# A three-block transformer on one core: a reordered attention slot and a modulation with the conditioning stationary

## What was changed

In attention the four scores of a slot are issued one or two at a time between the two halves of the row scores, the weighing stands in one piece at the end of the slot and works on the tile of two slots before (one before), the exponentials have three buffers in place of two, and ScalarE copies a pair's result ahead of the exponentials of a slot. The split of the maxima into two parts moves from VectorE to GpSimd (the sign moves into the keys' constant rows), and a phase has 77 slots in place of 76. In the modulation the condition is stationary, 32 columns of it with all but two zero, against 288 columns of weights, three of the six parts side by side in column groups of TensorE; the bias is one more row of the product. ScalarE copies the two rows of each part to SBUF, and small products with the identity turn them into columns, or spread them over the partitions for the gates. The single loads of the bias fall away, and `x` is loaded after the first block's weights.

```diff
...
@@ modulation
+                        for l in range(3):
+                            pe.wait_ge(ada_in[l].sem, ada_in[l].at(16 * 4))
+                            for sixes in ((0, 3, 2), (1, 4, 5)):
+                                for kt in range(3):
+                                    for six in sixes:
+                                        i, r = place(six)
+                                        K = KBIAS[kt]
+                                        mm = pe.matmul(ada_ps[i][r:r + 32, 0:C], sT[0:K, kt, :],
+                                                       wa[0:K, l, kt, six * C:six * C + C], start=kt == 0, stop=kt == 2)
+                                mm.then_inc(ada_ready.sem, 1)
+                            pe.wait_ge(ada_taken.sem, ada_taken.at(2 * l + 2))
...
+                            for ki, six in enumerate((0, 1, 3, 4)):
+                                i, q = place(six)
+                                for s in range(3):
+                                    for r in range(3 if s == 2 else 1):
+                                        n = R if s == 2 else P
+                                        mm = pe.matmul(col_ps[q // 32][R * r:R * r + n, ki, s, 0:B],
+                                                       ada[q:q + B, l % 2, i, s * P:s * P + n],
+                                                       ident[q:q + B, q:q + B], start=True, stop=True)
+                            mm.then_inc(cols_ready.sem, 1)
...
+                                for b in range(B):
+                                    mm = pe.matmul(gate_ps[:, 2 * gi + b, 0:C],
+                                                   ident[q:q + B, q + b:q + b + 1].broadcast_to([B, P]),
+                                                   ada[q:q + B, l % 2, i, :], start=True, stop=True)
+                            mm.then_inc(gates_ready.sem, 1)
...
-                            for ki, six in enumerate((0, 1, 3, 4)):
...
-                                        for kt in range(3):
-                                            K = KROWS[kt]
-                                            pe.matmul(col_ps[R * r:R * r + n, l, ki, s, 0:B],
-                                                      wa[0:K, l, kt, six * C + s * P:six * C + s * P + n],
-                                                      sT[0:K, kt, :], start=kt == 0, stop=kt == 2)
...
-                                        mm = pe.matmul(gate_ps[:, n, 0:C], sTb[0:K, kt, b, :],
-                                                       wa[0:K, l, kt, six * C:six * C + C],
-                                                       start=kt == 0, stop=kt == 2)
...
@@ qkv_phase
-                        pool.memset(stack[:, :, 1, :, KD:KA].bitcast(F32), 1.0).then_inc(pool_done.sem, 1)
+                        pool.memset(stack[:, :, 1, :, KD:KA].bitcast(F32), -1.0).then_inc(pool_done.sem, 1)
@@ attention_phase
-                pr = sb(f"pr{l}{b}", [P, 2, 4, 512], ctx=ctx)
+                pr = sb(f"pr{l}{b}", [P, 3, 4, 512], ctx=ctx)
...
-                SLOTS = ROWS + BEHIND + 1
+                WEIGH_LAG = 2
+                SLOTS = ROWS + BEHIND + WEIGH_LAG
...
-                            c, v = s - BEHIND, s - BEHIND - 1
+                            c, v = s - BEHIND, s - BEHIND - WEIGH_LAG
                             if 0 <= c < ROWS:
-                                scores(pe, c, 0)
+                                score(pe, c, 0)
+                                score(pe, c, 1)
                             if s < ROWS:
-                                rows(pe, s, 0)
+                                rows(pe, s, 0, 0)
+                            if 0 <= c < ROWS:
+                                score(pe, c, 2)
+                            if s < ROWS:
+                                rows(pe, s, 1, 1)
+                            if 0 <= c < ROWS:
+                                score(pe, c, 3)
                             if 0 <= v < ROWS:
                                 weigh(pe, v)
-                            if 0 <= c < ROWS:
-                                scores(pe, c, 1)
-                            if s < ROWS:
-                                rows(pe, s, 1)
...
-                                link(dve.tensor_reduce(nm[:, :, :], mx[:, p % 2, :, :, :], AX_X, ALU.max), 1)
-                                link(dve.tensor_scalar(mp[:, :, 0, :], nm[:, :, :], -1.0, None, ALU.mult), 2)
-                                link(dve.scalar_tensor_tensor(mp[:, :, 1, :], nm[:, :, :], -1.0,
-                                                              mp[:, :, 0, :].bitcast(F32), ALU.mult, ALU.subtract), 3)
+                                dve.tensor_reduce(nm[:, :, :], mx[:, p % 2, :, :, :], AX_X, ALU.max).then_inc(max_found.sem, 1)
...
+                        def max_parts(p):
+                            pool.wait_ge(max_found.sem, max_found.at(p + 1))
+                            if p > 0:
+                                pool.wait_ge(col_free.sem, col_free.at(turn_entry(p - 1) + 1))
+                            pool.tensor_copy(mp[:, :, 0, :], nm[:, :, :]).then_inc(max_step.sem, 1)
+                            pool.wait_ge(max_step.sem, max_step.at(2 * p + 1))
+                            pool.tensor_tensor(mp[:, :, 1, :], nm[:, :, :], mp[:, :, 0, :].bitcast(F32), ALU.subtract
+                                               ).then_inc(max_step.sem, 1)
...
```

More of the change, by code:

```diff
@@ L94, in build @@
         w_loaded = signal("w_loaded")
-        biases_in = signal("biases_in")
+        ada_ready = signal("ada_ready")
+        ada_taken = signal("ada_taken")
+        cols_ready = signal("cols_ready")
+        gates_ready = signal("gates_ready")
+        gate_taken = signal("gate_taken")
+        modc_taken = signal("modc_taken")
         x_loaded = signal("x_loaded")
@@ L141, in build @@
         max_step = signal("max_step")
+        max_found = signal("max_found")
         mm_done = signal("mm_done")
@@ L185, in modulation, with place @@
                 condT = sb("condT", [P, 3, B], ctx=ctx)
[L186 to L190, removed]
+                sT = sb("sT", [P, 3, 32], ctx=ctx)
+                ada = sb("ada", [P, 2, 2, C], ctx=ctx)
+                ada_ps = [bank(f"ada_ps{i}", ctx) for i in range(2)]
+                col_ps = [bank(f"col_ps{i}", ctx, (P, 4, 3, 8)) for i in range(2)]
                 gate_ps = bank("gate_ps", ctx, (P, 4, 512))
                 KROWS = (P, P, R)
-                BIASES = 3 * (2 + 4 * 5)
+                KBIAS = (P, P, R + 1)
+                SIXES = {0: (0, 0), 3: (0, 32), 2: (0, 64), 1: (1, 0), 4: (1, 32), 5: (1, 64)}
+                def place(six):
+                    return SIXES[six]
                 with nc.Block() as block:
@@ L196, in _ @@
                     def _(sp):
-                        def load(dst, src):
-                            sp.dma_start(dst, src).then_inc(biases_in.sem, 16)
                         for s in range(3):
@@ L207, in _ @@
                         for l in range(3):
-                            wd, bd = w["ada_w"][l], w["ada_b"][l]
                             for s in range(3):
-                                sp.dma_start(wa[0:KROWS[s], l, s, :], wd[s * P:s * P + KROWS[s], :]
+                                sp.dma_start(wa[0:KROWS[s], l, s, :], w["ada_w"][l][s * P:s * P + KROWS[s], :]
                                              ).then_inc(ada_in[l].sem, 16)
[L212 to L216, removed]
-                            for ki, six in enumerate((0, 1, 3, 4)):
[L218 to L223, removed]
@@ L225, in _ @@
-                        sp.dma_start(x[:, :, :], x_in.rearrange("b (t p) c -> p (b t) c", p=P)).then_inc(x_loaded.sem, 16)
-                        mem.load_qkv(sp)
[L229 to L235, removed]
+                            sp.dma_start(wa[R:R + 1, l, 2, :], w["ada_b"][l].rearrange("(o c) -> o c", o=1)
+                                         ).then_inc(ada_in[l].sem, 16)
@@ L237, in _ @@
+                            if l == 0:
+                                sp.dma_start(x[:, :, :], x_in.rearrange("b (t p) c -> p (b t) c", p=P)).then_inc(x_loaded.sem, 16)
+                        mem.load_qkv(sp)
                     @block.gpsimd
                     def _(pool):
+                        pool.memset(sT[:, :, :], 0.0).then_inc(pool_done.sem, 1)
+                        pool.wait_ge(pool_done.sem, pool_done.at(1))
+                        pool.memset(sT[R:R + 1, 2, 0:B], 1.0).then_inc(pool_done.sem, 1)
@@ L239, in _ @@
+                        pool.wait_ge(pool_done.sem, pool_done.at(2))
                         pool.memset(modc[:, :, :, :, :], 0.0).then_inc(pool_done.sem, 1)
-                        pool.wait_ge(pool_done.sem, pool_done.at(1))
+                        pool.wait_ge(pool_done.sem, pool_done.at(3))
                         for ki in (1, 3):
@@ L246, in _ @@
                     def _(pe):
-                        pe.wait_ge(dve_done.sem, dve_done.at(3))
```

(110 more changed lines are left out.)

5 lines of the change are left out of this document (1 added, 4 removed).

## The computation

```python
ada = silu(c) @ W_ada + b_ada                      # per batch entry: 6 x 288 numbers
sh_a, sc_a, g_a, sh_m, sc_m, g_m = split(ada, 6)
h = layernorm(x) * (1 + sc_a) + sh_a
q, k, v = split_heads(h @ W_qkv + b_qkv)           # 16 heads of 18 channels
attn = softmax(q @ k.T / sqrt(18))                 # 1024 x 1024 per head
x = x + g_a * ((attn @ v) @ W_proj + b_proj)
h = layernorm(x) * (1 + sc_m) + sh_m
x = x + g_m * (gelu(h @ W_1 + b_1) @ W_2 + b_2)
```

## Baseline

| | before |
|---|---|
| median of 3 runs | 3284.51 us (3257.46 to 3294.22) |
| profiled execution: its time, its span | 3292.27 us, 3290.5 us |
| mean granted TensorE clock | 0.911 |
| busy: PE, PEld | 2641.3 us (80%), 1715.5 us (52%) |
| busy: DVE, ACT, POOL | 1997.2 us (61%), 1271.1 us (39%), 131.2 us (4%) |
| row maxima, L1202 (DVE) | 912.7 us, mean 1221 ns |
| exponentials, L1177 (ACT) | 804.3 us, mean 602 ns, 336.9 us idle before them |
| scores, L1134 (PE) | 533.6 us, 96.5 us idle before them, released by ACT |
| row scores, L1114 (PE) | 461.3 us, 54.2 us idle before them |
| weighing, L1144 (PE) | 422.2 us, 22.5 us idle before it |

### Its profile

One profiled execution on the slowest core, in us unless ns is written; L12 is line 12 of the kernel. 1 busy time (PEld: TensorE's weight loads), 2 busy tenths in 40 slices (PEclk: granted clock), 3 DMA queues, 4 the chain that ended last, 5 costly groups with the idle time before them and its releaser, 6 DMA issues. The chain is left out here.

```text
span 3290.5 us, 44819 instructions
## 1 busy us (share of the span) xinstructions
PE 2641.3 (80%) x15882; PEld 1715.5 (52%) x15882; DVE 1997.2 (61%) x3975; ACT 1271.1 (39%) x2634; POOL 131.2 (4%) x200
## 2 busy tenths in 40 slices
PE   7576758977896797897789659889896897789678
PEld 5434544326333695333533359889895333533368
DVE  0346757845883745883688264554557883788274
ACT  0000024763574313575367321111114574467331
POOL 0000000001000001000100000000001000100000
PEclk9999998998898798899899769999997898799779
DMA  4200000000001000000000110100000000000100
GB/s 129 61 0 1 0 9 1 12 18 1 5 12 42 9 15 9 1 15 15 1 5 15 47 37 0 37 19 17 1 1 23 5 12 15 1 5 15 47 1 29
DMA packets 55407, 56.54 MB, mean 17 GB/s; under 512 B 29446, under 2 KB 44760, under 8 KB 54954
## 3 DMA queue, kind: packets, MB, share of 16 engines
q1 hardware_dynamic: 55244, 54.39, 5.9%
HBM read 50.38 MB, written 2.75 MB: 16 GB/s over the span
## 5 line engine op out<-in xcount | busy, mean ns | idle before, releaser
L1202 DVE TENSOR_REDUCE mx<-row_ps 128x2 f32<-128x1024 f32 x768 | 912.7, 1221 | 179.1 <-PE row_ps L1114 177.6
L1177 ACT ACTIVATE pr<-cps 128x512 f32<-128x512 f32 x1536 | 804.3, 602 | 336.9 <-PE cps L1134 335.2
L1134 PE MATMUL cps<-qs,ks 56*128 56x512 f32 x1536 | 533.6, 482 | 96.5 <-ACT pr L1177 96.5
L1134 PEld LDWEIGHTS cps<-qs,ks 56*128 56x128 f32 x1536 | 214.9, 189 | 603.3 <-ACT pr L1177 572.6
L1114 PE MATMUL row_ps<-ks,qs 54*128 54x512 f32 x1536 | 461.3, 484 | 54.2 <-DVE mx L1202 48.6
L1144 PE MATMUL o_ps<-pr,val 128*32 128x512 f32 x3072 | 422.2, 622 | 22.5 <-ACT o_sb L1183 15.5
L1429 ACT ACTIVATE g<-up 128x512 f32<-128x512 f32 (+1 forms) x240 | 133.3, 555 | 557.5 <-PE up L779 550.5
L777 PE MATMUL up<-hh,w1h 128*128 (+1 forms) x864 | 250.6, 290 | 66.3 <-DVE w L706 66.3
L1452 PE MATMUL dn<-w2h,gh 128*128 128x288 f32 x864 | 255.4, 296 | 0.0
L1453 PE MATMUL dn<-w2l,gh 128*128 128x288 f32 x864 | 255.0, 295 | 0.0
L1454 PE MATMUL dn<-w2h,gl 128*128 128x288 f32 x864 | 254.2, 294 | 0.0
(11 more groups left out here) (249 smaller groups left out, 3362.9 us busy)
## 6 DMA issues: line engine op xcount, KB each, us to landing
inv_b<-inv_d SPq DMA_DIRECT2D x192, 64.0 KB, 2.0
w2r<-in_fc_w SPq DMA_DIRECT2D x6, 1296.0 KB
w1r<-in_fc_w SPq DMA_DIRECT2D x12, 576.0 KB
wa<-in_ada_w SPq DMA_DIRECT2D x6, 864.0 KB, 9.4
wv<-in_rot_W SPq DMA_DIRECT2D x3, 1536.0 KB
sums<-o_sb SPq DMA_DIRECT2D x192, 2.0 KB, 1.7
wqr<-in_qkv_w SPq DMA_DIRECT2D x6, 432.0 KB
w1r<-in_fc_w SPq DMA_DIRECT2D x18, 144.0 KB
```

The lines of the kernel that those rows point to most:

```text
L1134: pe.matmul(col_ps[n % 3][:, :], ks[r:r + KA, p, kt * P:kt * P + P], qs[r:r + KA, p, qh * 512:qh * 512 + 512], start=True, stop=True).then ...
L1177: act.activation(pr[:, c % 2, e, :], col_ps[n % 3][:, :], ACT.Exp).then_inc(col_free.sem, 1)
L1202: dve.tensor_reduce(mx[:, p % 2, :, t, half], row_ps[half][:, :, :], AX_X, ALU.max).then_inc(rowmax.sem, 1)
```

## Forecast, written ahead of the run

TensorE was taken to set the pace in steady attention, ScalarE once the row maxima run out. From 3284.5 us, 87 (waits), 21 (ends) and 55 (modulation), together 163, gave 3122, stated as 3125, range 3080 to 3190.

## Timing with the edit

Change in run time: -3.8%.

The changed kernel takes 3158.93 us (median of 4 runs, 3130.47 to 3169.22), the kernel before beside it 3281.55 us: a ratio of 0.9624, 95% interval 0.9553 to 0.9695. A second measurement of both gave 3143.5 us against 3282.3 us, 138.8 us less, a ratio of 0.959 (0.9558 to 0.9622). The profiled execution took 3130.47 us, at a span of 3128.7 us; the mean granted TensorE clock is 0.873, where before it was 0.911.

The account below looks back on a forecast made before the run.

Parts of the forecast that it names:

- The waits in steady attention: Steady attention slots: scores spread over the slot and a lagging weighing remove waits of 0.23 and 0.33 us, 87 us in all.
- The lag: Steady attention: weighing two slots behind lets the pair's copy go by, removing a 0.33 us wait per pair.
- The split: Split of the row maxima on POOL (GpSimd) in attention: has most of a slot to finish and should cost nothing.
- The modulation: Modulation ahead of everything: fewer products, 17 us a layer, 51 in all, ending near 70 us, 55 us less.
- The ends of the phases: Eleven slots per phase after the row maxima: ScalarE's 2.06 us, say 2.15, bounds them; 3.5 us a phase, 21 saved.
- the way to the other side: Half clock in a third of 320 overlapped slots: 280 us lost, about 3400 us; slower by over 1%: 0.03.

## Looking back

### Why the prediction was right in the main and short in one term

The main cause of the measured 122.6 us (138.8 in a second measurement): the modulation became 57.5 us shorter, and the new order of TensorE's products in an attention slot (the stretch from one weighing to the next) took out the waits for ScalarE, 80 us in six phases. Against that, in the traces at hand, the slots behind a phase's last row maximum, its end, paid more where the granted clock fell to half: about 10.8 us an end in place of 6.5.

- **The waits in steady attention.** The prediction was that spreading the scores over the slot removes a 0.23 us wait per slot and a 0.33 us wait per pair, 2.2 us a pair and 87 us in all. Measured: a pair fell from 23.64 to 21.56 us, 2.08 us; the stretch with row scores fell by 13.4 us a phase, 80 in all. With only the old order of products put back into the changed kernel a pair took 23.64 us again, with both waits, and the kernel 3219.6 us against 3143.5. So the mechanism is shown, and it needs the order. That the sum came so near is in part luck: a 0.23 us wait taken out made a slot 0.18 us shorter (2.84 to 2.66), and the slot in which the maxima are turned gave 0.45 (3.33 to 2.88), for which the sum had no term beyond the wait.
- **The lag, the third buffer, the early copy, the split on GpSimd.** The prediction gave the lag a part (the copy "has gone by"); with the lag, the buffer and the early copy kept but the old order of products, the wait for the copy was there, 0.33 us. Whether the order would do without them was not run. The split was forecast to cost nothing on GpSimd; the slot with the turn took 2.88 us with it there, and 2.88 with it put back on VectorE.
- **The modulation.** Forecast 17 us a block and 55 us less; measured 15.7 us and 57.5 us, and with this part alone changed the kernel took 3226.6 us against 3271.6, its stage being 57.0 us shorter. The total was right by errors that met: each of these products is two instructions in the trace, so 18 wide ones at 0.58 us an instruction would have been 20.9 us, not 10.4; but the three column groups overlap, and the 36 instructions took 6.43 us, 0.18 each. The 20 small products and 4 wide ones behind them, forecast at 5.3 us, took 4.66 + 4.20 = 8.9. The Trainium skill (TensorEngine Tiling (Array Packing), Theoretical Speedup) gives up to four times for a stationary side of 32 columns; the trace, with three groups in use, has 0.58 / 0.18 = 3.2, a rough figure, since the two numbers come from two different streams of products. Both kernels paid the half clock's price here: a 288-column product of the modulation took 687 ns in either (medians), and a 288-column product of the projection behind attention took 684 ns where the granted clock was 0.50 and 402 where it was 1.00.
- **The ends of the phases: the step that failed.** The prediction took the slots after the last row scores to become bound by ScalarE's 2.06 us once the scores stood ahead of the weighing, 3.5 us a phase and 21 in all. At the full clock such a slot took 2.66 us, as before, and an end 41.7 to 42.0 us where it had been 41.9 to 42.8. (The 20.54 us from copy to copy that the prediction divided by eight were seven slots of 2.67, one weighing, and 0.8 us in front of the first; so 2.57 was no slot's time.) Three banks hold three scores; with row scores gone, the fourth waits 0.51 us for its bank, the weighing of 1.06 us stands behind it, and ScalarE idles 0.60 us until the next score has come through. With the weighing put one score earlier in these slots alone, the wait moved to the third score and the slot took 2.61 us: four exponentials, 2.06 us, and 0.55 idle. So in either place ScalarE's time is not the bound: the weighing blocks TensorE, and three banks do not cover it. That a fourth bank would was not run.
- **The clock in the ends.** The prediction named the half clock (0.50 of full, 1.2 GHz) as the way to the other side, but in the overlapped slots. There the clock did not fall: in the trace of the changed kernel it was 0.50 for the first 2 to 6 us of a phase's overlapped slots, left over from the stretch before, and then 1.00, with TensorE busy for 118.15 of 120 us in one phase. It fell in the ends, where TensorE waits in each slot. In four traces with the new order (the changed kernel twice, once with the old modulation, once with the split on VectorE) the clock fell while slots were still running in 11 of 24 ends; a slot then took 4.13 us, and the end 47.3 to 55.1 us in place of 41.8. In three traces with the old order (the kernel before, the new modulation alone, the old order put back) it did so in 7 of 18, and the end took 46.9 to 49.9 us. The two shares do not differ by more than so few ends allow; the price does, and with it the moment of the fall: 9 to 12 us behind the last row maximum in nine of the 11 (22 in two), 16 to 22 us in the seven. The surplus over the undisturbed end, summed per trace and averaged, is 30 us with the new order and 15 with the old: about 15 us given back. 57.5 + 80.4 - 15 = 123 us. This sum is an estimate that rests on seven traces of different kernels, in which the surplus runs from 11.5 to 54 us with the new order; that it meets the first measurement's 122.6 us to the microsecond is luck, and the second measurement had 138.8. That the long ends make up the difference between executions is seen when the changed kernel was run again: its span of 3134.3 us is 3117 (the first trace without its long end) plus the surplus of its two long ends, 16.9 us. What makes the clock fall in one end and not in the next, with the same instructions, stays open, and so does why it fell earlier with the new order.
- **The rotation.** In the first trace of the changed kernel 42 of the rotation's 48 products of 512 columns took 592 ns, the full clock's time, in place of 1057, which made that stage 20.4 us shorter than in the one trace of the kernel before. All six traces with the new modulation have some such products (8 to 43 of 48), the two with the old one none. Still this is probably a small part of the gain: seven executions of the kernel before fall into two groups, four of 3261 to 3272 us at a mean clock of 0.877 to 0.881 and three of 3290 to 3294 at 0.910 to 0.912, the second with the clock of the trace that shows the slow rotation, and some 20 us apart; and single executions with the new modulation also reach 0.910 to 0.912. That the first group has the fast rotation is inferred, not seen, and seven later executions are not so cleanly apart (3270 to 3295 us, six of them at 0.871 to 0.881).
- **The range.** 3080 to 3190 us held 3158.93; the point, 3125, was 34 us low, by the 21 us that the ends did not yield, by the clock there (an estimated 15), and by 7 us less from the waits, against 2.5 more from the modulation; the point had been rounded up by 3 us, and the kernel before measured 3 us less than when the sum was made.

The Trainium skill (TensorE: Matmul & The Clock Gate, What's actually happening) says of the clock that "the default state is throttled, and activity releases the throttle". The traces show two levels, 1057 and 592 ns for the same product. Being busy alone did not release it here: in the kernel before, a stretch of the rotation in which TensorE was busy 50.00 of 50 us stayed at 1057 ns to its end, and in the modulation, with TensorE busy 92.00 of 92 us, the products kept the half clock's 687 ns.

### What to carry to other kernels

Where one engine empties a few banks that another fills in order, place the long product that needs no bank behind the last fill of the round and other work between the fills: with the other parts of the change in place, the same instructions in another order were worth 2.08 us in 23.64. Check such a forecast in the stretch where the other work runs out: here three banks did not cover the long product and the hand-over behind it, and the slot stayed as long as it was. And compare stages in several traces before a difference between two single executions is explained: here they differed by 161.8 us and the medians by 122.6.

### What the runs showed of the hardware

- The same instructions in the ends of attention phases ran at a granted clock of 1.00 or 0.50 in one and the same execution: slots of 2.66 and 4.13 us, a weighing of 1.06 and 1.93 us, while ScalarE's four exponentials kept their time (2.06 and 2.08 us).
- The clock row of the page is full until the first record of the clock in a trace, and cannot be read there: in the kernel before, whose first record is at 470.3 us, it shows 9 in the slices over the modulation and the rotation, while a 288-column product took 687 ns (the projection's take 684 at a recorded 0.50 and 402 at 1.00) and a 512-column product 1057 ns, which took 592 ns in the changed kernel once the clock had risen (first record at 146.6 us). Nor can mean clocks of two kernels be compared across it: 0.911 before and 0.873 after, with the second the faster.
